# Chunk loop of a two-layer attention kernel: the softmax-weighted products issued two chunks behind the scores instead of one

### What is the reference?

```python
scores = jnp.einsum('bqhd,bkd->bhqk', q, k) * scale
scores = jnp.where(causal[None, None], scores, min_val)
attn = jax.nn.softmax(scores, axis=-1)
ctx = jnp.einsum('bhqk,bkd->bqhd', attn, v)
...
x = _layernorm(x + _L0_attn_ref(x, L0_attn_Wqkv_w, L0_attn_Wqkv_b, L0_attn_out_w, L0_attn_out_b), axis=-1)
x = _layernorm(x + _L0_ffn_ref(x, L0_ffn_Wa, L0_ffn_Wp, L0_ffn_w_std, L0_ffn_w_rec), axis=-1)
```

### What does the change do?

The loop over a window's chunks runs one step longer, and the pair L515/L518 handles chunk `cc - 2` instead of `cc - 1`. Nothing else is altered: the same instructions run, with the same tiles, and the broadcast (L402) is still issued in step `cc == 3`, now behind the pair of chunk 1 instead of that of chunk 2.

```diff
@@ -476,7 +476,7 @@
                 cp = c_ps[wb]
                 kmax = 4 * w + 4
                 tok_lpv = None
-                for cc in range(kmax + 1):
+                for cc in range(kmax + 2):
                     if cc < kmax:
                         c = cc
                         sb_i = c % 3
@@ -504,8 +504,8 @@
                                 "vector", (lambda v, sb_i=sb_i: v.tensor_mul(
                                     ptile[sb_i][:, 0:128], ptile[sb_i][:, 0:128], mask01[:, :])),
                                 waits=[tok_exp_bank[sb_i]], inc="ve")
-                    if cc >= 1:
-                        c = cc - 1
+                    if cc >= 2:
+                        c = cc - 2
                         sb_i = c % 3
                         q0 = max(w * 512, c * 128)
                         q1 = (w + 1) * 512
```

### What did one profiled run look like?

One profiled execution on the slowest core, in us unless ns is written; L12 is line 12 of the kernel. 1 busy time (PEld: TensorE's weight loads), 2 busy tenths in 40 slices (PEclk: granted clock), 3 DMA queues, 4 the chain that ended last, 5 costly groups with the idle time before them and its releaser, 6 DMA issues.

```text
span 4084.0 us, 32389 instructions; the slowest of 8 cores (4034.6 to 4084.0 us)
## 1 busy us (share of the span) xinstructions
PE 3105.4 (76%) x10566; PEld 990.1 (24%) x10566; DVE 994.6 (24%) x1751; ACT 1056.8 (26%) x1850; POOL 109.6 (3%) x174
## 2 busy tenths in 40 slices
PE   1577755778787777992898777997778777787698
PEld 0232311111111112441343332442111111111243
DVE  0111122333333333333000000002333333333243
ACT  0000022334343433331111101113334343334221
POOL 1000000000000000000000000001000000000100
PEclk8777766676676767996999988997677676767899
DMA  9523283000000001996986677873000000000564
GB/s 146 96 65 69 57 137 62 15 18 15 18 17 15 20 13 54 212 242 138 148 180 166 148 142 152 199 200 69 15 18 15 19 18 15 18 13 15 117 192 148
DMA packets 516114, 348.70 MB, mean 85 GB/s; under 512 B 347760, under 2 KB 497264, under 8 KB 507760
## 3 DMA queue, kind: packets, MB, share of 16 engines
q10 hardware_dynamic: 174336, 167.78, 14.4%
q1 hardware_dynamic: 248672, 119.05, 11.9%
q0 software_dynamic: 92944, 59.79, 11.6%
HBM read 287.33 MB, written 75.50 MB: 89 GB/s over the span
## 4 chain that ended last, share of the span: by engine, by line
PE 61%; DMA 19%; DVE 6%; issue 6%; ACT 6%; POOL 1%; SPq 1%; ACTq 0%; DVEq 0%; POOLq 0%
PE proj_ps L832 9%; PE proj_ps L300 8%; DMA vtok<-vstage 7%; PE c1op_ps L598 6%; PE c2op_ps L598 5%; PE a2l_ps L515 5%; PE a2c_ps L518 5%; PE a1l_ps L515 5%; PE a1c_ps L518 5%; PE a2s_ps L489 4%; PE a1s_ps L489 3%; PE a2bc_ps L402 3%; PE a1bc_ps L402 3%; ACT a2ptile L498 2%; ACT a1ptile L498 2%
## 5 line engine op out<-in xcount | busy, mean ns | idle before, releaser
L832 PE MATMUL proj_ps<-x2t_win,wagrp 128*128 128x512 bf16 x3072 | 710.3, 395 | 198.0 <-issue 88.5
L498 ACT ACTIVATE a1ptile<-a1s_ps,a1mbias 128x512 bf16<-128x512 f32 (+3 forms) x640 | 392.2, 623 | 505.4 <-PE a1s_ps L489 498.8
L498 ACT ACTIVATE a2ptile<-a2s_ps,a2mbias 128x512 bf16<-128x512 f32 (+3 forms) x640 | 391.8, 623 | 459.1 <-PE a2s_ps L489 452.7
L300 PE MATMUL proj_ps<-xT,wqT 128*128 128x512 bf16 x1152 | 327.3, 458 | 184.8 <-DMA wqT<-wqrows 126.9
L832 PEld LDWEIGHTS proj_ps<-x2t_win,wagrp 128*128 128x128 bf16 x3072 | 308.2, 101 | 600.2 <-issue 270.0
L515 PE MATMUL a1l_ps<-a1ptile,ones_c 128*1 128x512 bf16 (+3 forms) x640 | 270.6, 423 | 171.0 <-DVE a1ptile L504 130.3
L515 PE MATMUL a2l_ps<-a2ptile,ones_c 128*1 128x512 bf16 (+3 forms) x640 | 270.6, 423 | 124.8 <-DVE a2ptile L504 84.4
L518 PE MATMUL a1c_ps<-a1ptile,vtok 128*128 128x512 bf16 (+3 forms) x640 | 282.0, 441 | 0.0
L518 PE MATMUL a2c_ps<-a2ptile,vtok 128*128 128x512 bf16 (+3 forms) x640 | 281.8, 440 | 0.0
L489 PE MATMUL a1s_ps<-a1qh,kt 128*128 128x512 bf16 (+3 forms) x640 | 273.6, 446 | 0.4 <-ACT a1mbias L448 0.4
L489 PE MATMUL a2s_ps<-a2qh,kf 128*128 128x512 bf16 (+3 forms) x640 | 272.2, 444 | 0.4 <-ACT a2mbias L448 0.4
(11 more groups left out here) (134 smaller groups left out, 1822.9 us busy)
## 6 DMA issues: line engine op xcount, KB each, us to landing
x2t_win<-x2t_spill ACTq DMA_DIRECT2D x48, 2048.0 KB, 10.6
qf_spill<-qstage SPq DMA_DIRECT2D x128, 128.0 KB, 2.2
c1x_win<-x ACTq DMA_DIRECT2D x16, 1024.0 KB, 11.8
x_spill<-c1y_rows SPq DMA_DIRECT2D x16, 1024.0 KB, 10.4
c2x_win<-x_spill ACTq DMA_DIRECT2D x16, 1024.0 KB, 10.5
out<-c2y_rows SPq DMA_DIRECT2D x16, 1024.0 KB, 9.1
wagrp<-wa POOLq DMA_DIRECT2D x32, 480.0 KB, 17.7
wqrows<-wqkv POOLq DMA_DIRECT2D x18, 512.0 KB, 5.9
```

Source lines behind the costliest of these rows:

```text
L300: last = t.matmul(pst[:, :], wq_b[:, c * 128:(c + 1) * 128], xT[:, c * S + w * 512: c * S + (w + 1) * 512], start=(c == 0), stop=(c == NCH ...
L498: s.activation(ptile[sb_i][:, 0:n], sp[:, (q0 - w * 512):(q0 - w * 512) + n], AF.Exp, bias=mbias[:, hb:hb + 1])),
L832: last = t.matmul(pst[:, :], wg[:, c * (GF * 128) + g_in * 128: c * (GF * 128) + (g_in + 1) * 128], x2t_win[wbx][:, c * SW2:(c + 1) * SW2] ...
```

### How long did it take before?

| item | value |
|---|---|
| time, 3 runs | median 4102.99 us (4074.92 to 4146.0) |
| profiled execution: time / span | 4085.53 us / 4084.0 us |
| PE busy | 3105.4 us, 76% of the span |
| ACT busy, DVE busy | 1056.8 us (26%), 994.6 us (24%) |
| score matmul L489, a1 | x640, mean 446 ns |
| exponential L498, a1 | x640, mean 623 ns |
| denominator matmul L515, a1 | x640, mean 423 ns |
| context matmul L518, a1 | x640, mean 441 ns |
| mask multiply L504, a1 | x256, mean 218 ns |
| reciprocal L529, a1 | x64, mean 3343 ns |

### What happened to the run time?

The changed kernel takes 3849.23 us (median of 10 runs, 3814.22 to 3930.79) against 4092.1 us of the kernel before (10 runs, 4051.53 to 4146.0). In some executions of any kernel the cores of one die show a lower clock and take some per cent longer; the ratios leave those out, and of two experiments, `tail` and `early`, only one run was free of it, so that they have no ratio.

What follows compares the result with a forecast made beforehand. The prediction took TensorE to bound both attentions. 105 us of waits plus 24 in window 0 minus 29 at the broadcast gave 100 us; 25 for the clock made 4103 - 125, about 3978 us, range 3885 to 4075.

Steps and rivals of the forecast that it cites:

- I add 25 us for that, without a row that fixes it: Both attentions: fewer gaps may let TensorE's granted clock, averaging 0.68, rise earlier in a head; 25 us gained.
- About 105 us of waits removed in front of the denominator matmul: Both attentions: of 269 us of waits for masks and exponentials, about 127 us is left after stalls that stay; 105 gone.
- The stall behind the reciprocal at a head's start: Start of each head: about 3.0 of 3.30 us stays, the mask being queued behind the reciprocal; 32 heads keep 96 us.
- 24 us gained in window 0: Window 0: scaling runs under the last pair, the next reciprocal starts some 0.75 us sooner, 32 times; 24 us gained.
- 29 us lost: Window 3: the broadcast, already waiting 0.37 us for the reciprocal, waits about 0.9 us more, 32 times; 29 us lost.
- The strongest way to the other side: Broadcast's longer wait returns in three windows per head, 86 us, leaving about 4060 us; chance of within 2% 0.33.
- That TensorE sets the pace of the attentions: Both attentions: TensorE is the limit, busy 228.34 of 300 us, against 113.02 us for ScalarE.

Runs made afterwards that it cites:

- tail: Kernel before with the lag of two only at the masked chunks of windows 1 to 3; 3864.86 us, one run, against 4049.22 to 4101.74 us.
- early: Kernel before, lag of one kept, with only the broadcast of the reciprocal issued one pair earlier; 4079.53 us against 4051.89, 4063.81 and 4091.2 us.

### Why was the prediction right on the direction and wrong on the size?

The main cause of the gain is TensorE's clock. The same 2112 matmuls of each attention ran at a granted clock of 0.75 and 0.79 instead of 0.69, and the two attentions took 1846 instead of 2100 us, 254 us less, which holds the whole gain of the kernel (ratio 0.941, interval 0.936 to 0.946). Two runs show that this is cause and not company. With the lag of two only from a window's start to its masked chunks, TensorE's waits for exponentials and masks summed to 280 us against 264 us before on the same core, and still the kernel took 0.937 of the time before (0.922 to 0.951) at an attention clock of 0.79 and 0.81. With the old order and useless score matmuls laid into the gaps, it took 0.955 of the time (0.942 to 0.967) at a clock of 0.81 and 0.83, though it had more to do.

- "I add 25 us for that, without a row that fixes it": this step failed. The prediction said that fewer gaps may let the clock rise earlier in a head, and gave it a token sum. The waits that changed explain about 42 us of the 254: 93 us of waits for masks and exponentials gone, 17 us less wait at the chain between heads, 68 us more at the broadcast. Of the other 212 us, 186 us are less busy time for the same matmuls, which is the clock's part and over seven times the 25 us; 26 us are idle time outside those waits, which no run here traces to a cause. The rows to size it were there. In one head of the kernel before, window 1 ran its 27 matmuls in 13.07 us at a clock of 0.50, window 2 took 17.91 us at 0.61, and window 3 ran at 1.00. What an earlier rise could give back was several us in each of 32 heads (window 1 took 9.02 us in a head of the changed kernel), not under one.
- About 105 us of waits removed in front of the denominator matmul: right in mechanism and nearly in size. It was 93 us: waits for a mask from 214.7 to 143.6 us, for an exponential from 54.2 to 32.2 us. The stall behind the reciprocal at a head's start stayed as forecast, 3.19 us instead of 3.30.
- 24 us gained in window 0, because the scaling behind the broadcast ends sooner and so the next reciprocal starts sooner: right, and somewhat large. TensorE's wait for the query copy at the start of the chain between heads fell from 157.5 to 140.9 us over both attentions, 17 us. It hangs on the broadcast's place: with that place alone moved it was 139.0 us, with the lag of two and the broadcast put back 156.4 us.
- 29 us lost because the broadcast, reached one pair earlier, waits for the reciprocal in window 3: this term was mis-sized. It took a wait of 0.37 us, shown once in the rows, for that of every head; the totals have it once in the first attention and not at all in the second. The waits of the broadcast grew by 68 us, in about 65 places of some 1.0 us, so in two windows of a head and not one. The strongest way to the other side, the wait coming back in three windows, was thus half true. What it left out is that the clock can fall behind such a wait: in a window 3 of the changed kernel the broadcast waited 1.38 us, and the clock fell from 1.00 to 0.57 behind it; the window took 17.21 us against 16.80 before. With the lag of two and the broadcast put back to its old place, the kernel took 0.914 of the time before (0.899 to 0.928): the moved broadcast gave back about 2.8% of the time, over 100 us, against the 29 us forecast, and of the 97 us that its two attentions differ by, 80 us are TensorE's busy time. The moved broadcast by itself, with a lag of one, made no difference that can be told (4079.53 us against 4051.89 to 4091.2 us).
- That TensorE sets the pace of the attentions: right, and the reason why the clock carries through to the end.

What stays open is which gap holds the clock down. A lag of two at the masked chunks alone also raised it, to 0.76 and 0.71 on one core, with a gain of some 150 us for 27 us of mask waits saved. So the gap at a window's start isn't the only one that counts. Of the gaps at window starts, the first behind the chain between heads looks like the one that matters: the lag of two at window starts and the useless matmuls both removed the wait of 0.5 us there, in every head of the first attention, and left most of those in windows 2 and 3. No run removes it alone, and with the lag of two at the masked chunks it stayed though the clock rose. Nor does the length of a gap settle it: in the changed kernel the clock fell behind a wait of 1.02 us in front of the broadcast, with the broadcast alone moved a wait of 1.15 us there left it at 1.00, and in that run the attentions' clock rose to 0.73 although the broadcast waited 107 us more.

The Trainium skill, page "TensorE: Matmul & The Clock Gate", Part 1, "What's actually happening", says of the clock: "the default state is throttled, and activity releases the throttle." The trace before the change agrees: in the head shown, 0.50 in the window behind the stalled start and the chain, and 1.00 two windows later. The same part of that page of the Trainium skill says that for modelling the loss to ramping is under 1% of a typical kernel's span. For this kernel, whose clock falls and rises again in every head that is shown, the runs disagree, and the measurement decides: useless work in the gaps alone took 4.5% off the whole kernel.

### What carries over to other kernels?

Where TensorE sets the pace and its granted clock lies well between 0.50 and 1.00, read the clock stretch by stretch before adding up waits, since gaps of half a microsecond can cost several times their length through the clock. As an estimate: the lag of two at the window starts alone took 248 us off both attentions, while 45 waits of 0.5 to 0.7 us went there and others grew in their place, which is about 5.5 us for each wait that went. A reordering that leaves the sum of the waits as it was can then still gain, and even useless matmuls in the gaps can tell whether the clock is the cause. After such a change, look for the waits that it moved rather than removed, since a longer wait in one place can bring the clock down again. It need not, so test it by putting that place back alone.

### What did the runs show of the hardware that was not expected?

Within a head the granted clock went between two levels, 0.50 and 1.00, and the matmuls followed it: a denominator matmul of 512 columns is shown with 0.58 us at 0.50 and 0.38 us at 1.00, the two-pass broadcast with 2.07 and 1.09 us. In the changed kernel waits of 1.02 and 1.38 us before the broadcast were followed by a fall of the clock; before the change 0.37 us was not, and with the broadcast alone moved 1.15 us was not. In these rows the length of the wait doesn't by itself tell whether the clock falls.
